# Batch normalisation and PReLU of a graph attention layer, computed on turned rows

**Trace summary.** One profiled execution on the slowest core, in us unless ns is written; L12 is line 12 of the kernel. 1 busy time (PEld: TensorE's weight loads), 2 busy tenths in 40 slices (PEclk: granted clock), 3 DMA queues, 4 the chain that ended last, 5 costly groups with the idle time before them and its releaser, 6 DMA issues. The chain is left out here.

```text
span 12183.1 us, 181492 instructions
## 1 busy us (share of the span) xinstructions
PE 7465.9 (61%) x39150; PEld 6258.1 (51%) x39151; DVE 7033.2 (58%) x13761; ACT 2504.9 (21%) x8974; POOL 6611.3 (54%) x6703
## 2 busy tenths in 40 slices
PE   5944444366665777546355554646677667667776
PEld 4844444355554555434254444635555555555555
DVE  6844444433335888866744545675555655565555
ACT  3500000111110000046300001323333233323332
POOL 0088888366642666423146664316666566656665
PEclk8966666555557888789776666768999899989998
DMA  4355555322214666555234443413333333333333
GB/s 123 73 97 95 95 96 97 91 67 66 67 48 113 215 215 213 172 117 161 84 100 129 127 128 103 113 52 130 130 132 130 115 133 130 130 117 130 130 130 122
DMA packets 828986, 1436.29 MB, mean 118 GB/s; under 512 B 183536, under 2 KB 494940, under 8 KB 788432
## 3 DMA queue, kind: packets, MB, share of 16 engines
q1 hardware_dynamic: 531808, 981.94, 25.1%
q0 software_dynamic: 297072, 453.23, 16.6%
HBM read 1115.44 MB, written 320.07 MB: 118 GB/s over the span
## 5 line engine op out<-in xcount | busy, mean ns | idle before, releaser
L1639 POOL DMA_INDIRECT T<-gather_d,srci x2508 | 2391.9, 954 | 1709.7 <-remote 613.4
L1688 PE MATMUL PS<-T,W 128*128 128x512 f32 x1248 | 812.6, 738 | 1099.2 <-issue 620.9
L861 POOL DMA_INDIRECT added_d<-T,slots x832 | 1300.8, 1563 | 282.9 <-issue 224.4
L1228 PE MATMUL PS<-T,ident 128*128 128x256 f32 (+1 forms) x3328 | 1092.6, 412 | 528.3 <-issue 367.5
L943 DVE TENSOR_TENSOR T<-T,PS 128x128 f32 (+1 forms) x2098 | 561.4, 287 | 1277.6 <-remote 917.0
L1226 PE MATMUL PS<-T 128*128 x3328 | 1053.5, 401 | 356.6 <-issue 353.2
L1177 POOL DMA_INDIRECT T<-wide_d,srci x832 | 847.9, 1019 | 689.8 <-PEq L71 270.7
L1177 POOL DMA_INDIRECT T<-gather_d,srci x832 | 802.8, 965 | 706.4 <-PEq L71 239.2
L966 POOL DMA_INDIRECT T<-gather_d,srci x832 | 825.4, 992 | 579.7 <-issue 232.4
L1228 PEld LDWEIGHTS PS<-T,ident 128*128 128x128 f32 x3328 | 723.1, 245 | 754.8 <-issue 443.9
L1448 PE MATMUL PS<-T 128*128 128x260 f32 (+1 forms) x3328 | 757.0, 383 | 448.3 <-DVEq L1501 394.3
(11 more groups left out here) (250 smaller groups left out, 15271.1 us busy)
## 6 DMA issues: line engine op xcount, KB each, us to landing
T<-quads_d SPq DMA_DIRECT2D x315, 1024.0 KB
T<-edge_rows_d SPq DMA_DIRECT2D x210, 512.0 KB
edge_rows_d<-T SPq DMA_DIRECT2D x209, 512.0 KB
T<-onehot_t_d SPq DMA_DIRECT2D x416, 256.0 KB
T<-gather_d,srci POOLq DMA_INDIRECT x4172
T<-edge_rows_d SPq DMA_DIRECT2D x210, 256.0 KB
onehot_t_d<-T SPq DMA_DIRECT2D x208, 256.0 KB
edge_rows_d<-T SPq DMA_DIRECT2D x208, 256.0 KB
```

Source lines behind the costliest of these rows:

```text
L861: gp.indirect_dma_start(added_d[u][:, :], bass.IndirectOffsetOnAxis(ap=slots[:, k:k + 1], axis=0), part(OUT[r], u), None, compute_op=ALU.a ...
L1228: last = T_.matmul(spot(r, u), ident[:, :], part(R[r], u, width), start=False, stop=True)
L1639: gp.indirect_dma_start(part(R[n % RING], u), None, gather_d[:, :], bass.IndirectOffsetOnAxis(ap=srci[:, k:k + 1], axis=0)).then_inc(rows_ ...
L1688: T_.matmul(bank(2 + i), w2, RT[i], start=True, stop=True).then_inc(products_made.h, 1)
```

**Timings so far.**

- median of three executions: 12190.39 us
- the profiled execution's own time: 12185.13 us
- its span: 12183.1 us
- mean granted TensorE clock: 0.767
- busy: PE / DVE / ACT / POOL: 7465.9 / 7033.2 / 2504.9 / 6611.3 us
- busy in the stretch 5970 to 6130 us: PE / DVE / ACT: 4.29 / 147.89 / 1.79 us
- granted clock in the same stretch: 0.50

**Computes.**

```python
def _bn(h, g, b):
    mu = jnp.mean(h, axis=0)
    var = jnp.var(h, axis=0)
    return (h - mu) * jax.lax.rsqrt(var + EPS) * g + b

def _prelu(h, a):
    return jnp.where(h > 0, h, a * h)

h = _gatv2(x, src, dst, edge_attr, Wl1, bl1, Wr1, br1, We1, att1, cb1, H, HID, True)
h = _prelu(_bn(h, bng1, bnb1), pa)
h = _gatv2(h, src, dst, edge_attr, Wl2, bl2, Wr2, br2, We2, att2, cb2, 1, OUT, False)
h = _prelu(_bn(h, bng2, bnb2), pa)
return h + (x @ skipW + skipb)
```

**Modification.**

`turned_norm` takes the place of `norm_prelu`. VectorE divides by the denominator chunk by chunk; TensorE turns each chunk's blocks, and ScalarE takes them out of PSUM with the bias added and the sum over the chunk's nodes accumulated beside. A partition then holds a feature. VectorE subtracts the mean (one number of a partition) from each quarter (a chunk of one half of the features), ScalarE squares it with a sum accumulated, and a few operations on one or two columns make scale and shift. Scale, shift and slope are not applied there: `turned_norm` returns them as descriptions, which `node_linear` takes as sources that are turned already (`bent`). For each chunk of those, ScalarE computes relu(scale y + shift) and relu(-scale y - shift), VectorE joins them with the slope in one operation, and TensorE multiplies without a transpose and without a copy. The next weights are loaded inside the block of `turned_norm`. In the second convolution the normalised rows enter the skip product as a second source with the identity as weights, and the separate addition to X is gone. The three vectors cb, gamma and beta are loaded as columns, one number of a partition at a time.

```diff
@@ -149,6 +149,7 @@
         goes_on = sb("goes_on", [HEADS, ALL])
         came_on = sb("came_on", [HEADS, ALL])
         pa_col = sb("pa_col", [P, 1])
+        feature = sb("feature", [P, 64])
         has = sb("has", [P, BLOCKS])
         slot_idx2 = sb("slot_idx2", [P, TURN], I32)
         slots = sb("slots", [P, RING * GROUP], I32)
@@ -204,6 +205,7 @@
         kept_in = ring_of("kept_in")
         rows_made, weighted, sums_made, out_made, slots_made = (sig(n) for n in ("rows_made", "weighted", "sums_made", "out_made", "slots_made"))
         rows_added = sig("rows_added")
+        parts_made = sig("parts_made")
         centred, squared, rows_ready = (sig(n) for n in ("centred", "squared", "rows_ready"))
         scattered = [sig(f"scattered_{k}") for k in range(COPIES)]
         scattered_read = [sig(f"scattered_read_{k}") for k in range(COPIES)]
@@ -408,6 +410,11 @@
 
 
             K, n_out, chunks = len(srcs), len(outs), BLOCKS // NB
+            plain = [k for k in range(K) if isinstance(srcs[k], tuple)]
+            bent = [k for k in range(K) if k not in plain]
+            KP, KB = len(plain), len(bent)
+            side = lambda q: LG[:, q % 4 * NB * DIM:(q % 4 + 1) * NB * DIM]
+            turned_rows = lambda j, k: room(j, k) if k in plain else srcs[k]["rows"](j)
             view = lambda spec, j: (spec[0][:, j * NB * spec[1]:(j + 1) * NB * spec[1]]
                                     .rearrange("p (u w) -> p u w", w=spec[1]))
             cut = lambda spec, j: view(spec, j)[:, :, spec[2]:spec[2] + DIM]
@@ -424,8 +431,8 @@
                     def transposes(j):
                         if fed:
                             pe.wait_ge(rows_ready.h, rows_ready.at(j + 1))
-                        for k in range(K):
-                            q = j * K + k
+                        for i, k in enumerate(plain):
+                            q = j * KP + i
                             if q >= 2:
                                 pe.wait_ge(turned_out.h, turned_out.at(q - 1))
                             for u in range(NB):
@@ -433,13 +440,16 @@
                             last.then_inc(turned.h, 1)
 
                     def products(j):
-                        pe.wait_ge(turned_out.h, turned_out.at((j + 1) * K))
+                        if plain:
+                            pe.wait_ge(turned_out.h, turned_out.at((j + 1) * KP))
+                        if bent:
+                            pe.wait_ge(rows_ready.h, rows_ready.at((j + 1) * KB))
                         for n, o in enumerate(outs):
                             if j * n_out + n >= 2:
                                 pe.wait_ge(added.h, added.at(j * n_out + n - 1))
                             for u in range(NB):
                                 for k in range(K):
-                                    last = T_.matmul(part(sums(j * n_out + n), u), part(room(j, k), u), o["w"][k],
+                                    last = T_.matmul(part(sums(j * n_out + n), u), part(turned_rows(j, k), u), o["w"][k],
                                                      start=k == 0, stop=k == K - 1)
                             last.then_inc(products_made.h, 1)
 
@@ -464,11 +474,17 @@
                         act.wait_ge(vv_done.h, vv_done.at(1))
                         S_.activation(spread[:, :], spread[:, :], ACT.Sqrt).then_inc(ac_done.h, 1)
                     for j in range(chunks):
-                        for k in range(K):
-                            act.wait_ge(turned.h, turned.at(j * K + k + 1))
+                        for i, k in enumerate(bent):
+                            q, b = j * KB + i, srcs[k]
+                            if q >= 4:
+                                act.wait_ge(rows_ready.h, rows_ready.at(q - 3))
+                            S_.activation(side(q), b["rows"](j), ACT.Relu, bias=b["less_shift"], scale=b["less_scale"])
+                            S_.activation(b["rows"](j), b["rows"](j), ACT.Relu, bias=b["shift"], scale=b["scale"]).then_inc(parts_made.h, 1)
+                        for i, k in enumerate(plain):
+                            act.wait_ge(turned.h, turned.at(j * KP + i + 1))
                             if j >= 2:
                                 act.wait_ge(products_made.h, products_made.at((j - 1) * n_out))
-                            S_.activation(room(j, k), turn(j * K + k), ACT.Copy).then_inc(turned_out.h, 1)
+                            S_.activation(room(j, k), turn(j * KP + i), ACT.Copy).then_inc(turned_out.h, 1)
 
                 @block.vector
                 def _(dve):
@@ -486,6 +502,10 @@
                             V.scalar_tensor_tensor(h, h, 0.0, each(of_chunk(spread, j), DIM), ALU.max, ALU.mult).then_inc(rows_ready.h, 1)
                         elif before is not None:
                             before(c, j).then_inc(rows_ready.h, 1)
+                        for i, k in enumerate(bent):
+                            q, b = j * KB + i, srcs[k]
+                            dve.wait_ge(parts_made.h, parts_made.at(q + 1))
+                            V.scalar_tensor_tensor(b["rows"](j), side(q), b["less_slope"], b["rows"](j), ALU.mult, ALU.add).then_inc(rows_ready.h, 1)
 
                     if norm is not None:
                         for j in range(chunks):
@@ -525,8 +545,9 @@
                                          view(outs[n]["to"], j)).then_inc(stored.h, 16)
                     if stores:
                         sp.wait_ge(stored.h, stored.at(16 * chunks * len(stores)))
-            for s, n in ((added, chunks * n_out), (products_made, chunks * n_out), (turned, chunks * K),
-                         (turned_out, chunks * K), (stored, 16 * chunks * len(stores)), (rows_ready, chunks * fed),
+            for s, n in ((added, chunks * n_out), (products_made, chunks * n_out), (turned, chunks * KP),
+                         (turned_out, chunks * KP), (stored, 16 * chunks * len(stores)), (rows_ready, chunks * (KB + fed)),
+                         (parts_made, chunks * KB),
                          (centred, chunks * normed), (squared, by_scalar * normed), (vv_done, normed), (ac_done, normed)):
                 s.passed(n)
 
@@ -1511,66 +1532,96 @@
             scalar_gate.passed(2 * (GROUPS + 2))
             pool_gate.passed(2 * (GROUPS + 2))
 
-        def norm_prelu(heads, width, col):
-
-
-            both = width + heads
-            y, z = blocks(T2, width), blocks(T1, width)
-            num = blocks(T1, both)
+        def turned_norm(heads, width, names, weights):
+
+            K, both, chunks = width // DIM, width + heads, BLOCKS // NB
+            w, size = width // heads, NB * P
+            y, num = blocks(T2, width), blocks(T1, both)
             rden = LG[:, 0:BLOCKS * heads].rearrange("p (t h) -> p t h", h=heads)
-            cb, gamma, beta = (W[:, col + k * width:col + (k + 1) * width] for k in range(3))
-            tot = LG[:, 1024:1024 + width]
-            scale = LG[:, 1536:1536 + width]
-            real = small[:, 50:51]
-            left = NODES - (BLOCKS - 1) * P
-            pa = pa_col[:, 0:1]
-
-            def totals(dve, c, tab, ready, passed):
-
-                c.link(V.tensor_reduce(scale, tab.rearrange("p t f -> p f t"), AX.X, ALU.add))
-                dve.sem_inc(vv_done.h, 1)
-                dve.wait_ge(pe_done.h, pe_done.at(ready))
-                c.link(V.tensor_scalar(tot, bank(0, width), 1.0 / NODES, None, ALU.mult))
-
+            rows = lambda j, k: T1[:, j * NB * both + k * size:j * NB * both + (k + 1) * size]
+            turn = lambda q: PS[:, 1024 * (q % 4):1024 * (q % 4) + size]
+            last_node = NODES - (BLOCKS - NB) * P
+            real = lambda j: size if j < chunks - 1 else last_node
+            junk = lambda q: T2[:, q % 2 * size:q % 2 * size + size]
+            cols = lambda n: feature[:, 2 * n:2 * n + K]
+            cb, gamma, beta, mean, scale, shift, less_scale, less_shift = (cols(n) for n in range(8))
+            pa, less_slope = pa_col[:, 0:1], feature[:, 16:17]
+            sums, squares = feature[:, 20:20 + chunks * K], feature[:, 40:40 + chunks * K]
+            by_half = lambda t: t.rearrange("p (k j) -> p k j", j=chunks)
+            quarters = [(j, k) for j in range(chunks) for k in range(K)]
             with nc.Block() as block:
+                @block.sync
+                def _(sp):
+                    with nc.allow_non_contiguous_dma(reason="one number of each partition"):
+                        for name, col in zip(names, (cb, gamma, beta)):
+                            sp.dma_start(col.unsqueeze(2), I[name].rearrange("(k p a) -> p k a", p=P, a=1)).then_inc(loaded.h, 16)
+                    sp.dma_start(pa, bias_row(I["L2_pa"], 1)).then_inc(loaded.h, 16)
+                    sp.wait_ge(loaded.h, loaded.at(64))
+                    for at, parts, ap in weights:
+                        sp.dma_start(W[0:parts, at:at + ap.shape[1]], ap).then_inc(loaded.h, 16)
```

(120 more changed lines are left out.)

**Predicted.** VectorE alone was taken to bound both normalisations, 224.8 and 116.4 us. The new phases summed to 98 and 65 us, saving 127 and 51, together 178 us: 12012 us, within 11975 to 12055.

**Outcome.** Faster: a run takes 1.6% less time than it did.

The changed kernel takes 11989.81 us (11985.58 to 11994.86) against 12188.39 us before: 0.9839 of it, 95% interval 0.9828 to 0.9851, or 198.6 us less. The profiled execution took 11985.58 us with a span of 11983.4 us.

The account below looks back on a forecast made before the run.

Parts of the forecast that it names:

- VectorE as the bound: Both normalisations before the change: VectorE's serial passes alone set the time, 224.8 and 116.4 us, TensorE and ScalarE idle.
- the overlap: Both normalisations: the new order spreads the work over three engines, such as centring hidden under the squares.
- the products behind TensorE: First normalisation's node products: they stay TensorE's at 6.33 us a chunk, 44 us.
- The theory that I brought to the experiments: Both stretches: less work in cheaper passes is the larger part of the 194 us gain, hiding behind other engines the smaller.
- Loads and the first eviction: Start of each normalisation: first eviction waits for column loads, some 4 us; over 100 us each would give about 12220 us.
- turning with sums: Transposes and evictions with accumulated sums, plus column loads, at the start of each normalisation: 22 us, then 13 us.
- Scaling as operand work ahead of the products: First node products: TensorE sets the pace at 44 us, with only the first bent chunk counted ahead of them.
- a start at the lower clock: First normalisation's products: TensorE begins at its lower clock, costing 3.5 us.
- squares: Second statistics phase: centring hidden under ScalarE's 14 squares, 16.5 us in the first normalisation, 8.5 us in the second.
- the small operations: Between squares and products: small operations and ScalarE's root, 4.5 us in each normalisation.
- the turn from one block of the program to the next: Ahead of the products: the block's turn and the first bent chunk, 5.5 us, then 5 us.
- products with the tail: End of each stretch: node products, lower-clock start and tail, 49.5 us in the first, 34 us in the second.

**Why the prediction was right.**

The forecast was 178 us less, 12012 us; measured were 198.6 us less, 11989.81 us, inside the range of 11975 to 12055. VectorE as the bound, the overlap and the products behind TensorE came as forecast. One phase came out right partly by luck, and several terms were too large.

**The main cause.** Before, VectorE alone carried the normalisation: 260.1 us busy in two stretches of 341.7 us, with TensorE at 79.9 and ScalarE at 22.0 us. After, VectorE has 91.7, ScalarE 94.0 and TensorE 98.0 us in 147.3 us. Three things make up the 194.5 us by which the two stretches are shorter: less work, more of it side by side, and less time in which no engine works. The sum of the three engines' busy times fell from 362.0 to 283.7 us, 78.2 us; and that sum exceeds the elapsed time by 136.5 us where it was 20.2 us before, 116.2 us more. Of these, counted over the instructions of both traces, 91.9 us are engines at work side by side (an engine that works beside another is counted once more), and 24.3 us are time in which none of the three worked: 27.7 us before, 3.4 us after. Most of the 27.7 us stood where one block of the program ended and the next began, with bare loads: 8.24 and 6.28 us ahead of the two normalisations, and behind them, between VectorE's last pass and TensorE's first transpose, 6.07 and 4.23 us:

```profile
6108.85 13.23 DVE L1559 SCALAR_TENSOR_TENSOR T<-T 128x12544 f32<-128x12544 f32 x1
...
6128.15 5.95 PE L432 MATMUL PS<-ident,T 128*128 128x128 f32 x28 [56.12 <-PEq L394]
...
8116.00 6.69 DVE L1559 SCALAR_TENSOR_TENSOR T<-T 128x6272 f32<-128x6272 f32 x1
...
8126.92 3.22 PE L432 MATMUL PS<-ident,H 128*128 128x128 f32 x14 [30.17 <-PEq L394]
```

A run shows that less work and overlap both count: with the overlaps of the statistics and of the scaling taken out and the loads bare, the stretches gave back 85.6 us and kept 108.9 us. The theory that I brought to the experiments, that less work is the larger part, falls: both parts are large, and by this count the engines side by side are the larger. Busy times carry TensorE's slower level of the clock in them, so the split is near, not exact.

**VectorE as the bound** (right). The groups of VectorE instructions in the first stretch of the kernel before and, below them, of three engines in that of the changed one show what became of its passes (busy us and mean ns, then idle time):

```profile
L1530 DVE TENSOR_REDUCE LG<-T 128x256 f32<-128x12544 f32 x2 | 42.2, 21086 | 0.1
...
L1548 DVE TENSOR_TENSOR T<-T,LG 128x12544 f32<-128x12544 f32 x1 | 13.2, 13225 | 0.0
...
L1558 DVE TENSOR_SCALAR T<-T,pa_col 128x12544 f32<-128x12544 f32 x1 | 6.8, 6752 | 0.0
```

```profile
L508 DVE SCALAR_TENSOR_TENSOR T<-LG,feature,T 128x896 f32<-128x896 f32 x14 | 15.7, 1146 | 7.2 <-ACT T L482 7.2
L481 ACT ACTIVATE LG<-T,feature 128x896 f32<-128x896 f32 x14 | 15.7, 1120 | 1.1 <-PEq L1552 1.1
L482 ACT ACTIVATE T<-T,feature 128x896 f32<-128x896 f32 x14 | 15.7, 1119 | 0.0
...
L1589 ACT ACTIVATE T<-T 128x896 f32<-128x896 f32 x12 | 11.2, 935 | 1.2 <-DVE T L1608 1.2
...
L1608 DVE TENSOR_SCALAR T<-T,feature 128x896 f32<-128x896 f32 x14 | 8.4, 681 | 0.0
```

The two strided reductions of 21.1 us each became sums that ScalarE accumulates on passes it makes anyway, at some 0.08 us of the pace of each quarter (a pass over 896 columns); with the sums put back on VectorE, now along contiguous rows, the stretches grew by 28.2 us. The bias came nearly free with the eviction: evictions with a bias and no sum began every 0.90 us, the copies before the change, without either, every 0.82 us where two followed at once. The subtraction of the mean fell from 13.2 to 8.4 us, because on turned rows the mean is one number of a partition and the operation has a single tensor as source. The Trainium skill, VectorE: DVE Perf Modes, section "The perf-mode tier table (the rule you actually need)", has fp32 tensor_scalar in SBUF at twice the rate of tensor_tensor; the trace agrees, 6.75 against 13.22 us for the same 12544 columns, and the 14 short passes keep most of that.

**Loads and the first eviction** (the size of the loads right, what they held up wrong). I feared that the loads of single numbers to each partition would hold the first eviction, and allowed 4 us. From the first issue to SyncE's passing of the wait for them they took 4.2 us in both convolutions (5946.20 to 5950.40, 7897.68 to 7901.84 us), but beside VectorE, which needs 3.9 and 1.9 us for the denominators and the first chunk's division; my sum had no term for that. The first eviction began 1.85 and 2.24 us after the first transpose; before the change, with no load to wait for, it was 1.76 us both times. So the loads held it up by no more than 0.1 and 0.5 us. That the turning with sums was forecast at 22 us and took 21.6 is luck in part: the 22 was not the sum of its own terms (15.5 us of evictions, or up to 21 us of transposes, and 4 us of loads), and the head of the phase was division and not loading. With every overlap taken out, the loads bare again and the extra blocks account for 17.3 us of the 85.6 us given back, as a difference between runs.

**Scaling as operand work ahead of the products** (right). TensorE was to set the pace of the products, with scaling hidden after the first chunk: forecast 44 us and 3.5 us for a start at the lower clock, measured 47.1 us. Done apart, the same scaling cost 38.8 us over both convolutions, and the products still took 46.5 us. In the second convolution VectorE's separate addition of 6.7 us is gone as well; no run takes that out alone.

**Sizes that were off.** The first stretch was forecast at 98 us and took 92.3, the second at 65 us and took 55.0. By terms, forecast and measured: turning with sums 22 and 21.6 us, then 13 and 12.2; squares 16.5 and 14.4, then 8.5 and 7.8, since I put the pace of ScalarE at 1.1 us a quarter and it was 0.93 (the readout of a sum runs while the passes around it do); the small operations 4.5 and 2.0 us, both times; the turn from one block of the program to the next, with the first chunk, 5.5 and 5.9, then 5 and 4.0; products with the tail 49.5 and 48.5, then 34 and 29.0. The two largest misses are the small operations, which on columns of one or two numbers take 0.17 us each (the rows of 256 numbers before took 0.3 to 1.8 us; most of the 2.0 us is now ScalarE's load of the table for the root, 1.28 us on the path, which before the change ran at the start of the normalisation beside VectorE), and the second products, priced at 4.2 us a chunk where the chunks with transposes came every 3.9 us and the tail was shorter. In sum the terms made the forecast saving 15.7 us too small; with the end of the second stretch, put 0.5 us early, and rounding it is 16.5 us.

**Outside.** Some 5 us of the 199.7 us between the two spans lie where nothing was changed (16.4 us less ahead of the two stretches, 11.2 us more between and behind them). The new tile and semaphore alone made no difference (1.0002, interval 0.9993 to 1.0012). The cause stays open.

**What to carry to other kernels.**

When one engine walks serially over a whole table while the others stand idle, look for a layout in which its operands become one number of a partition: then sums ride on the eviction, biases, scales and shifts become operands of passes that are made anyway, and what is left can hide behind the products that follow. Price such a change by stretch and by the slowest engine of each phase, and split the gain afterwards into less busy time, more overlap and less time in which no engine works; a removal of single overlaps does not show the whole of the second.

**What was not expected of the hardware.**

- A column operand cost ScalarE about 0.1 us a pass, in pace as in length. Passes of 896 columns without one took 0.92 us and began every 0.82 us (the copies out of PSUM before the change, where two followed at once); with a bias they took 1.01 us and began every 0.90 us (in the changed kernel with the sums put back on VectorE); with bias and scale they took 1.12 us and began every 1.03 us. The Trainium skill, ScalarE: Activation LUTs, section "What ACT_TABLE_LOAD costs", says that each such operand adds about 93 ns and that passes back to back overlap by as much; the trace agrees. In the products this cost nothing, as TensorE sets the pace there.
- A reduction over a stride was slow for its size: 21.1 us for 12544 columns, against 15.6 us for nearly as many in 14 contiguous pieces, in the changed kernel with the sums put back on VectorE. The strided one also makes 256 sums of 49 numbers each, where a piece makes one, so that the stride is the cause is not shown.
- TensorE began the products at the lower level of its clock after 23.5 us without work, and stood at the full level behind the first few microseconds. For three neighbouring pieces of the first stretch, the lines give the length, the busy time of TensorE, its weight loads, VectorE, ScalarE and GpSimd with the number of instructions, the granted clock, the DMA share and GB/s:

```profile
5966.00:5989.50 23.50, 0.00 (x0) 0.00 (x0) 12.13 (x25) 21.21 (x40) 0.00 (x0) 0.55 0.00 0
5989.50:5996.00 6.50, 6.48 (x31) 6.48 (x32) 3.45 (x3) 6.50 (x7) 0.00 (x0) 0.53 0.01 3
5996.00:6037.00 41.00, 40.58 (x363) 40.36 (x361) 23.86 (x23) 16.90 (x17) 0.00 (x0) 1.00 0.27 78
```
